# One state-space stage for four sequences, with both silus of a pass from ScalarE's silu table in unit 0

### What does this kernel compute?

```python
x = ...                                   # the layers before
def block(u):                             # 512 positions, ED = 256 channels, N = 16 states, R = 64
    xz = u @ W_in
    xs, z = xz[..., :ED], xz[..., ED:]
    xc = silu(causal_conv(xs, conv_w, 4 taps) + conv_b)
    dbc = xc @ W_x
    dt, Bm, Cm = split(dbc, [R, R + N])
    delta = softplus(dt @ W_dt + b_dt)
    A = -exp(A_log)
    dA = exp(delta[..., None] * A)                        # per channel and state
    dBx = delta[..., None] * Bm[:, :, None, :] * xc[..., None]
    h = scan(h = dA * h + dBx)                            # along the 512 positions
    y = einsum('blen,bln->ble', h, Cm) + Dp * xc
    return (y * silu(z)) @ W_out
y = layernorm(x)                          # without weights
for _ in range(6):
    y = block(rmsnorm(y, rms_w)) + 2 * y
x = x + layernorm(y) * ln_w + ln_b
x = ...                                   # the layers behind
```

### What does the change do?

stage_ln_y goes; the loop of rounds is split into two loops, and stage_mamba stands between them and runs once, for all four sequences (24 passes). The rounds hand x over in DRAM (x_mid), and the stage hands y on in DRAM (y_mid). The layer norm is done at the head of the stage. The work ahead is moved: mean, convolution and gate are made two passes ahead, dbc and dt one pass ahead, and the head uses several PSUM banks. Both silus of the next pass are single ScalarE operations in unit 0, followed by a load of the exp and ln table set; GpSimd keeps only deltas and state_input. The diff, cut to its core:

```diff
-DEEP, RING, AHEAD = 3, 6, 3
+DEEP, RING, AHEAD, ZRING = 3, 6, 3, 3
 # stage_local, SyncE
+                sp.wait_ge(s["x_new"], GROUP)
+                sp.dma_start(x_mid[bass.ds(g * GROUP, GROUP), :, :].rearrange("b p s -> p b s"), k.x[:, :, :]).then_inc(s["x_out"], 16)
+                sp.wait_ge(s["x_out"], 16)
 # stage_mamba
-    CHAINS = GROUP * DEPTH
+    CHAINS = BATCH * DEPTH
+            @block.sync
+            def _(sp):
+                for c in range(BATCH):
+                    sp.dma_start(m.y(c), x_mid[c, :, :]).then_inc(s["x_in%d" % c], 16)
+                for c in range(BATCH):
+                    sp.wait_ge(s["y_new"], CHAINS - BATCH + c + 1)
+                    sp.dma_start(y_mid[c, :, :], m.y(c)).then_inc(s["y_out"], 16)
+                sp.wait_ge(s["y_out"], 16 * BATCH)
 # GpSimd: low_x, times_x, low_z, times_z are gone
+                for u in range(UNITS):
+                    p, t = u // NS, u % NS
+                    if t == 14 and p + 1 < CHAINS:
+                        deltas(p + 1)
+                    if u + 2 < UNITS:
+                        state_input(u + 2)
 # TensorE, units
+                    a, b = p + 2, p + 1
+                    spread_b(u + AHEAD + 1)
                     if t == 0:
+                        skip(p)
+                    if a < CHAINS:
                         if t == 1:
+                            conv(a, 0, 0)
                         if t == 3:
+                            conv(a, 1, 0)
+                        if t == 5:
+                            gate_in(a, 0)
+                        if t == 6:
+                            gate_in(a, 1)
+                    if b < CHAINS:
+                        if t == 7:
+                            dbc(b)
                         if t == 9:
+                            rest(b, 1)
                         if t == 10:
+                            dt(b, 0)
+                        if t == 11:
+                            dt(b, 1)
+                    if t == 12 and p > 0:
+                        out_product(p - 1)
+                    if t == 15 and p + 3 < CHAINS:
+                        mean(p + 3)
+                    spread_c(u + 2)
                     reduce(u)
+                    if a < CHAINS:
+                        if t == 1:
+                            conv(a, 0, 1)
                         if t == 3:
+                            conv(a, 1, 1)
+                    if t == 8 and b < CHAINS:
+                        rest(b, 0)
 # ScalarE: sigmoid_x and sigmoid_z are gone
+                def silu_x(q):
+                    act.wait_ge(s["xs_sb"], (q + 1) * ET)
+                    if q >= 2:
+                        act.wait_ge(s["y_ps"], (q - 2) * NS + 1)
+                    act.activation(m.xc[:, q % 2, :, :], conv_tile(q)[:, :, :], ACT.Silu).then_inc(s["xc_sb"], 1)
+                def silu_z(q):
+                    act.wait_ge(s["z_raw"], (q + 1) * ET)
+                    act.activation(m.zg[:, q % ZRING, :, :], m.zg[:, q % ZRING, :, :], ACT.Silu).then_inc(s["z_sb"], 1)
 # ScalarE, units
                     copy_b(u + AHEAD)
                     decay(u + 1, 0)
+                    if b < CHAINS:
+                        if t == 8:
+                            act.wait_ge(s["dbc_ps"], b + 1)
+                            first_part(b)
+                            step_out(b)
+                        if t == 9:
+                            next_part(b, 1)
+                        if t == 12:
+                            soft_exp(b)
+                    decay(u + 1, 1)
+                    if t == 0 and b < CHAINS:
+                        silu_x(b)
+                        silu_z(b)
+                        act.preload_act_table_set(EXPLN)
+                    if a < CHAINS:
+                        if t == 2:
+                            conv_out(a, 0)
                         if t == 4:
+                            conv_out(a, 1)
                         if t == 5:
+                            gate_out(a, 0)
                         if t == 6:
+                            gate_out(a, 1)
+                    if b < CHAINS:
                         if t == 9:
+                            next_part(b, 2)
                         if t == 10:
+                            dt_out(b, 0)
                         if t == 11:
+                            dt_out(b, 1)
                         if t == 12:
+                            soft_log(b)
+                    if p + 3 < CHAINS:
                         if t == 13:
+                            square(p + 3)
                         if t == 15:
+                            root(p + 3)
 # VectorE, units
                     weigh(u)
+                    if u == 1 or (t == 0 and 0 < p < CHAINS - 2):
+                        normed(p + 2)
                     if u + 1 < UNITS:
                         run_states(u + 1)
+                    if t == 12 and p > 0:
+                        finish(p - 1)
                     if t == NS - 1:
+                        gate(p)
 # stage_lowrank, SyncE
+                for dst, src, there in ((k.y, y_mid, s["y_in"]), (k.x, x_mid, s["x_in"])):
+                    sp.dma_start(dst[:, :, :], src[bass.ds(g * GROUP, GROUP), :, :].rearrange("b p s -> p b s")).then_inc(there, 16)
 # build
-            stage_ln_y(nc, k)
-            with ExitStack() as mmem:
-                m = mamba_tiles(nc, mmem)
-                stage_mamba(nc, k, mw, m)
+        with ExitStack() as mmem:
+            m = mamba_tiles(nc, mmem, k)
+            stage_mamba(nc, k, mw, m, x_mid, y_mid)
+        with nc.Fori(0, BATCH // GROUP) as g:
```

More of the change, by code:

```diff
@@ L1341, in _, with mamba_tiles, stage_mamba @@
                     tail(ITEMS - 1, h)
[L1345 to L1367, removed]
-    CHAINS = GROUP * DEPTH
+def mamba_tiles(nc, ctx, k):
+    m = Bag()
+    sb = lambda n, sh, dt=F32: ctx.enter_context(nc.sbuf_tensor(n, sh, dt))
+    m.y = lambda c: (k.x, k.y)[c // GROUP][:, c % GROUP, :]
+    m.cent = lambda c: (k.xc, k.xn)[c // GROUP][:, c % GROUP, :]
+    m.u = sb("m_u", [P, TAPS - 1 + S])
+    m.cv, m.rl, m.yg = [sb(n, [P, ET, S]) for n in ("m_cv", "m_rl", "m_yg")]
+    m.xc, m.dl, m.dx = [sb(n, [P, 2, ET, S]) for n in ("m_xc", "m_dl", "m_dx")]
+    m.zg = sb("m_zg", [P, ZRING, ET, S])
+    m.dts = sb("m_dts", [RANK, S])
+    m.parts = sb("m_parts", [6 * NS, 2, S], BF16)
+    m.bb, m.bx, m.hh = sb("m_bb", [P, DEEP, S]), sb("m_bx", [P, DEEP, ET, S]), sb("m_h", [P, RING, ET, S])
+    return m
+def stage_mamba(nc, k, mw, m, x_mid, y_mid):
+    CHAINS = BATCH * DEPTH
     UNITS = CHAINS * NS
@@ L1371, in stage_mamba @@
     BANK_C, BANK_DA, BANK_Y, BANK_B, PREP = 0, 2, 4, 6, 7
-    ps, y = k.ps, k.y
-    with Stage(nc, "rms_sq rms_ps rms_log rms_rstd u_sb x_ps xs_sb x_low x_sig xc_sb z_raw z_low z_sig z_sb dbc_ps part0 dts_sb "
+    ps = k.ps
+    mean_bank = lambda q: 0 if q == 1 else PREP
+    conv_bank = lambda q, e: BANK_Y + e if q < 2 else PREP
+    gate_bank = lambda q, e: BANK_B if q == 0 and e == 0 else PREP
+    conv_tile = lambda q: m.yg if q == 1 else m.cv
+    dt_bank = lambda q, e: BANK_DA + e if q == 0 else PREP
@@ L1439, in _, with center, spread_out @@
             def _(pe):
+                def center(c):
+                    pe.wait_ge(s["x_in%d" % c], 16)
+                    pe.matmul(ps[:, c, :], k.mean_mat[:, :], m.y(c), start=True, stop=True).then_inc(s["ln_mean"], 1)
+                def spread_out(c):
+                    pe.wait_ge(s["ln_sq"], c + 1)
+                    pe.matmul(ps[:, c, :], k.mean_mat[:, :], k.sq[:, c % 2, :], start=True, stop=True).then_inc(s["ln_var"], 1)
                 def mean(q):
                     pe.wait_ge(s["rms_sq"], q + 1)
[L1442 to L1446, removed]
+                    if q > BATCH - 1:
+                        pe.wait_ge(s["y_new"], q - BATCH + 1)
+                    if q == 1:
+                        pe.wait_ge(s["y_ready"], 1)
+                    if q == 2:
+                        pe.wait_ge(s["z_raw"], 2 * ET)
+                    if q == 3:
+                        pe.wait_ge(s["dt_abs"], 2 * ET)
+                    pe.matmul(ps[:, mean_bank(q), :], k.mean_mat[:, :], k.sq[:, q % 2, :], start=True, stop=True).then_inc(s["rms_ps"], 1)
                 def conv(q, e, part):
                     if part == 0:
[L1450 to L1453, removed]
+                        pe.wait_ge(s["u_sb"], q + 1)
+                        if q == 0 and e == 0:
+                            pe.wait_ge(s["zero_col"], 1)
+                        if q == 1:
+                            pe.wait_ge(s["xs_sb"], e + 1)
+                        if q > 1 and e == 1:
+                            pe.wait_ge(s["xs_sb"], q * ET + 1)
                     for j in (2 * part, 2 * part + 1):
-                        mm = pe.matmul(ps[:, PREP, :], mw.wtap[:, j, P * e:P * (e + 1)], m.u[:, j:j + S], start=(j == 0),
```

(160 more changed lines are left out.)

207 lines of the change are left out of this document (51 added, 156 removed).

### What did one profiled run look like?

The page is one execution under the profiler, slowest core; times in us unless marked ns, Lnnn a source line. Parts: engine busy times, 40 slices in busy tenths (PEclk is TensorE's granted clock), DMA queues, the critical chain, the costliest instruction groups (busy, mean ns, idle before and its releaser), DMA issues. The chain is left out here.

```text
span 4488.7 us, 37317 instructions
## 1 busy us (share of the span) xinstructions
PE 3594.7 (80%) x12324; PEld 1516.1 (34%) x12324; DVE 2661.7 (59%) x3340; ACT 2032.4 (45%) x3560; POOL 1681.2 (37%) x845
## 2 busy tenths in 40 slices
PE   7898987775877778768988989777758777777689
PEld 3433434442222323223334334344422323232233
DVE  4445644442888888864444456434418888888644
ACT  4415532323666665642244145323336665656422
POOL 0003432112767676720000034322127777767200
PEclk9999997886999999998989999978869999999999
DMA  2002000000000000010010020000000000000100
GB/s 58 1 0 66 1 1 9 17 9 0 0 1 0 0 1 1 0 61 0 5 46 1 0 66 1 1 9 17 9 1 0 1 0 0 1 1 0 61 0 5
DMA packets 69319, 50.54 MB, mean 11 GB/s; under 512 B 30997, under 2 KB 61029, under 8 KB 68349
## 3 DMA queue, kind: packets, MB, share of 16 engines
q1 hardware_dynamic: 69116, 48.06, 4.0%
HBM read 39.66 MB, written 1.05 MB: 9 GB/s over the span
## 5 line engine op out<-in xcount | busy, mean ns | idle before, releaser
L1750 DVE TENSOR_TENSOR_SCAN m_h<-ps,m_bx 128x512 f32<-128x512 f32 x768 | 912.8, 1214 | 352.0 <-ACT ps L1663 253.7
L1413 POOL TENSOR_TENSOR m_bx<-m_bb,m_dx 128x1024 f32<-128x1024 f32 x384 | 898.3, 2354 | 304.7 <-ACT m_bb L1653 271.3
L1526 PE MATMUL ps<-m_h,ident 128*128 128x512 f32 x1536 | 755.2, 614 | 276.6 <-DVE m_h L1756 273.6
L536 POOL TENSOR_TENSOR s_p<-s_p,s_ri 128x1024 f32<-128x1024 f32 x128 | 242.2, 1893 | 945.1 <-DVE s_ri L711 945.1
L1663 ACT ACTIVATE ps<-m_dl,mw_a 128x512 f32<-128x512 f32 x768 | 515.1, 686 | 14.7 <-DVE m_h L1750 7.3
L1526 PEld LDWEIGHTS ps<-m_h,ident 128*128 128x128 f32 x1536 | 271.6, 191 | 659.5 <-DVE m_h L1756 414.1
L1756 DVE TENSOR_TENSOR m_h<-m_h,ps 128x1024 f32<-128x1024 f32 x384 | 468.3, 1219 | 10.9
L1653 ACT ACTIVATE m_bb<-ps 128x512 f32<-128x512 f32 x384 | 228.0, 594 | 262.5 <-PE ps L1491 261.9
L1491 PE MATMUL ps<-m_parts,sel 96*128 96x512 bf16 x768 | 245.0, 385 | 21.0 <-ACT m_bb L1653 21.0
L1455 PE MATMUL ps<-m_u,mw_wtap 128*128 128x512 f32 x384 | 195.9, 636 | 49.2 <-DVE m_u L1741 40.1
L456 ACT ACTIVATE fsg<-ps,fba 128x512 f32<-128x512 f32 x128 | 87.9, 687 | 294.3 <-PE ps L427 294.3
(11 more groups left out here) (347 smaller groups left out, 6039.6 us busy)
## 6 DMA issues: line engine op xcount, KB each, us to landing
c_v<-c_v SPq DMA_DIRECT2D x8, 512.0 KB, 4.7
fwa<-in_L_wa SPq DMA_DIRECT2D x16, 256.0 KB
fwb<-in_L_wb SPq DMA_DIRECT2D x16, 256.0 KB
fwc<-in_L_ffn_w SPq DMA_DIRECT2D x16, 256.0 KB
c_v<-c_v SPq DMA_DIRECT2D x8, 384.0 KB, 5.8
ewa<-in_L_ffn_W SPq DMA_DIRECT2D x16, 128.0 KB, 2.6
ewb<-in_L_ffn_W SPq DMA_DIRECT2D x16, 128.0 KB, 2.6
ewc<-in_L_ffn_W SPq DMA_DIRECT2D x16, 128.0 KB, 2.7
```

Of the source, the lines that this page charges most:

```text
L536: pool.tensor_tensor(pr[:, n % RING, :, :], pr[:, n % RING, :, :], ri[:, n % RING, :, None].to_broadcast([P, 2, S]), ALU.mult).then_inc(s[ ...
L1413: pool.tensor_tensor(m.bx[:, u % DEEP, :, :], m.bb[:, u % DEEP, None, :].to_broadcast([P, ET, S]), m.dx[:, u // NS % GROUP, :, :], ALU.mul ...
L1526: mm = pe.matmul(ps[:, BANK_Y + e, :], k.ident[:, :], m.hh[:, u % RING, e, :], start=False, stop=(u % NS == NS - 1))
L1750: dve.tensor_tensor_scan(m.hh[:, u % RING, e, :], ps[:, BANK_DA + e, :], m.bx[:, u % DEEP, e, :], 0.0, ALU.mult, ALU.add).then_inc(s["h_sb ...
```

### How fast was the old version?

| | |
|---|---|
| median time | 4489.54 us (3 runs, 4488.52 to 4498.4) |
| the profiled execution | 4490.48 us, span 4488.7 us |
| mean granted TensorE clock | 0.93 |
| busy PE / DVE / ACT / POOL | 3594.7 / 2661.7 / 2032.4 / 1681.2 us |
| two rounds of 12 passes; first and last gating (m_yg) start | 1178.8 and 4203.6 us |

### Faster or slower?

The edit saved 7.8% of the run time.

The kernel became faster: 4139.82 us, the median of three runs (4137.2 to 4155.29), against 4489.54 us before. The ratio is 0.9225 with a 95% interval of 0.9186 to 0.9264, so 349.7 us are gone. The forecast was 4222 us with a range of 4165 to 4290: the direction was right, and the saving was larger by 82 us than forecast.

What follows compares the result with a forecast made beforehand. VectorE's scans and weighings, lengthened by waits for ScalarE, were taken to bound the state-space stage. From 4489.5 us, minus 225 for passes and 70 for heads, plus 28 for DRAM, came 4222 us, range 4165 to 4290.

Steps and rivals of the forecast that it cites:

- waits of ScalarE for products asked for too late: State-space stage: in-order ScalarE waits for a convolution asked for only moments before, delaying decays; these waits should nearly go.
- The wait of 7.12 us: State-space stage before the change: ScalarE's wait for the convolution at 1412 us, read as an example of late products.
- a pass of 62.3 us: State-space stage after the change: a pass falls from 71.7 to 62.3 us, saving 225 us over 24 passes.
- VectorE's work: State-space stage: VectorE is busy 59.3 us of a 71.7 us pass, and the change keeps that work.
- odd waits: State-space stage after the change: an allowance of 1.8 us a pass for further stalls.
- the heads: Before the first scan: one head instead of two saves 50 us, merged layer norm and shorter first head about 20.
- the crossing through DRAM: Sequences cross DRAM: two stores, two reloads, one load and one store in the stage cost about 28 us.
- The block: ScalarE, each pass: silus and table loads take 4.7 us, 6.6 with decays and copy, stalling VectorE some 1.2 us.
- GpSimd's share of the sigmoids: State-space stage: ScalarE also waits for GpSimd's four sigmoid operations a pass; these waits should nearly go.
- The other side: State-space stage: waits merely move, a pass stays 71.7 us plus the 4.7 us block, giving 4560 us; slower 0.02.

### Why was the prediction right in kind and too small in size?

**What saved the time.** VectorE's own work, most of it scans and weighings, is some 58 us a pass and what a pass has to last; the kernel before lost 12 us a pass beside it. Most of that was lost because ScalarE works in order: it stood waiting for products while VectorE waited for the decays queued behind. Rows of a usual pass of 71.4 us in the kernel before, with the granted clock at 1.00 (L1455 is the convolution, L1472 the dbc product, L1663 the decays):

```profile
1267.88 0.69 ACT L1600 ACTIVATE m_cv<-ps,mw_cols 128x512 f32<-128x512 f32 x1 [5.42 <-PE ps L1455]
1269.76 2.34 DVE L1750 TENSOR_TENSOR_SCAN m_h<-ps,m_bx 128x512 f32<-128x512 f32 x2 [2.76 <-ACT ps L1663]
1275.95 2.46 DVE L1750 TENSOR_TENSOR_SCAN m_h<-ps,m_bx 128x512 f32<-128x512 f32 x2 [2.60 <-ACT ps L1663]
...
1294.50 0.59 ACT L1626 ACTIVATE m_parts<-ps 32x512 bf16<-32x512 f32 x1 [3.21 <-PE ps L1472]
1296.89 2.34 DVE L1750 TENSOR_TENSOR_SCAN m_h<-ps,m_bx 128x512 f32<-128x512 f32 x2 [2.49 <-ACT ps L1663]
```

These three waits of VectorE are 7.85 of the 12.2 us that it was idle in this pass. The change asks for the products earlier or reads them later. With four sequences in turn the input of a pass two ahead is at hand, because it comes from a pass that has ended; with two sequences it would be the output of the running pass. The runs show it: with the convolution and the normed input that feeds it put back at their old units the kernel took 4281.75 us, and with the dbc product back too 4398.05 us, that is 142 and 258 us above the changed kernel's 4139.82 us. These two placements are the main cause. In both runs the convolution was still made two passes ahead, so here it is the distance in units between a product and ScalarE's read of it that counts, and not the pass in which it is made. The 258 us are not their exact share of the 350 us saved, since the waits that came back (2.98 and 3.43 us for the convolution, 2.81 and 0.60 us for dbc) are longer than those that had gone. Another 2.6 us a pass (1.43, 0.53 and 0.64 us) stood in the kernel before behind the mean of the next pass and the addition that ends the one before. They are gone in the changed kernel, which does both at other units; no run put these back. Nor did a run try an earlier product or a later read with two sequences, so it is not shown that four are needed.

**What was right.** The forecast said that waits of ScalarE for products asked for too late stand behind VectorE's idle time, and that they would nearly go. A pass fell from 71.4 to 59.27 us, and the scans' idle time from about 11 to 0.8 us a pass. The wait of 7.12 us that the forecast read stood in one of the passes that took 73.1 us; a usual pass has 5.42 us there. The sum did not rest on it.

**The step that failed: a pass of 62.3 us.** It was the sum of 59.3 us of VectorE's work, 1.2 us of stall at the block of two table loads and two silus, and 1.8 us for odd waits. A usual pass took 59.27 us. From the first scan to the end of the stage, 24 passes saved 281.4 us (1715.8 before, 1434.4 after), where 225 had been forecast. These 56 us are the larger part of the miss; by the profiled spans, 350.5 us were saved and 267 forecast, and the other 27 us are in the heads and the crossing through DRAM, below. Each of the three terms of the pass was too large:

- The block. The forecast set ScalarE's 6.6 us against 5.4 us of VectorE's work. It did not list that work; two scans, two weighings and the normed input come to 5.50 us in the trace, so it seems to have left out that the gating of the pass falls into the same stretch. The gating takes 1.29 us. With it both sides have nearly the same to do, and in the trace the scan behind the block starts some 0.2 us later than it otherwise would. With the block moved to unit 1, where neither the gating nor the normed input covers it, the stall was 1.90 us a pass, and the kernel took 4166.9 us.
- The odd waits. A pass has one of 0.65 us, behind the second copy of the convolution; all waits of the scans together are 0.8 us a pass.
- VectorE's work. Its busy time in a pass is 58.0 us after, against 59.2 us before. Two scans in a row take 2.33 us together and two scans with a wait between them 1.22 us each, and the scans' busy time over the whole stage fell from 912.8 to 895.6 us, which is 0.7 us a pass. The rest is not accounted for.

**The sigmoids were not the cause.** The forecast also blamed GpSimd's share of the sigmoids for the waits. With the table silu alone in the kernel before, the waits behind the convolution stayed at 2.76 and 2.60 us and the time rose from 4489.4 to 4549.01 us; with the sigmoids put back into the changed kernel from its third pass on, the time fell to 4123.24 us. The silu table, one of the two things that the change is about, costs about 17 us in this form, one block in unit 0, and the rest of the change brings the whole saving. The Trainium skill (ScalarE: Activation LUTs, section "Rules for kernel authors") advises to use the set that holds both exp and ln where both are needed, with one load instead of two. The run with the sigmoids stays in that set from its third pass on and is the shortest of all; it fits the advice but does not test it, since no run here had exp and ln in two sets.

**Smaller terms.** The head, the stretch from the end of the stage before to the first scan, was 65.7 and 65.5 us in the two rounds and is now 53.4 us, once. In it TensorE's first product starts 11.0 us after the end of the stage before instead of 4.7 us; these 6.3 us are the crossing through DRAM. Without them the heads saved 84 us, where 70 had been forecast. Outside the stage the kernel lost 8.7 us (359.2 us saved in heads and passes, 350.5 us in the span). If all of it is put to the crossing, that costs 15 us instead of the 28 forecast, but 8.7 us is what is left over and was not followed transfer by transfer. The trace shows that the reload is not hidden: behind the stage TensorE's next product started 9.9 us after the last addition instead of 2.6 us, waiting for y. So of the 27 us some 14 come from the heads and some 13 from the crossing.

**The other side.** The case in which the waits merely move and a pass stays at 71.7 us did not come about. With the convolution and the dbc product back at their old units, a pass came near to it, 69.4 to 71.0 us, with all four sequences and the silu block in place: four sequences in turn do little for a pass as long as these two products stay where they were.

### What carries over to other kernels?

An in-order engine that waits for a product holds up everything queued behind it, so the question to ask of a wait is what stands behind it and how long the bounding engine can live on what is already made; ask for the product a unit earlier, and look for independent work (more sequences in turn) that gives the room. When a block is put on an engine that feeds the bounding one, count all that the bounding engine does from the last feed before the block to the first behind it, rare operations too. A cheaper form of a function that needs another table set can cost more than the dear one, if the dear one fits into the gaps piece by piece.

### What did the hardware show unexpectedly?

- TensorE's clock took part in the waits. In the kernel before, four of twenty passes took 73.1 instead of 71.4 us. In one of them TensorE stood idle for 1.79 us ahead of the convolution, the granted clock was 0.70 from 1404 to 1408 us, and four matmul records of the convolution took 3.44 us instead of 1.88. But the same 1.79 us stand there in a pass of 71.4 us, at a granted clock of 1.00; what decides between the two is not shown. With the convolution and the dbc product back at their old units, the granted clock fell to 0.60 in four microseconds behind a stretch of short waits, four records of the sums took 3.36 instead of 1.88 us, and such passes lasted 71.0 instead of 69.4 us. With the silu block in the kernel before it fell to 0.50 (1444 to 1448 us) behind 3.70 us without work, and VectorE waited 2.11 us more. The durations of four records, 1.88 us at a granted clock of 1.00 and 3.36 to 3.78 us at the falls, fit the levels of 2.4 and 1.2 GHz that the Trainium skill names (TensorE: Matmul & The Clock Gate, "Part 1: The HAM clock gate"). In the changed kernel the granted clock stayed at 1.00 from 2200 to 3560 us, that is in all its usual passes. So a wait on a product can lengthen itself.
- A switch of ScalarE's table set cost its 1.28 us and nothing that can be seen beside it: the load starts 0.02 us after the decays end, and the silu 0.02 us after the load. The Trainium skill (ScalarE: Activation LUTs, "What ACT_TABLE_LOAD costs") gives the same 1283 ns for the load and adds a drain of about 1380 ns. The trace agrees with the first and shows no such second part: with it, the block of two loads and two silus would by estimate from that page have taken 7.4 us, and it took 4.61.
